# Units laid out in runs of 32, GRU weights split within LSTM steps, and the two halves of r*g made together

### Which function is being tuned?

```python
xW = jnp.einsum('ntd,dg->ntg', x, Wx) + b
def step(carry, xw_t):                       # LSTM, h0 = cond, c0 = 0
    prev_h, prev_c = carry
    a = xw_t + prev_h @ Wh
    i = sigmoid(a[:, :H]); f = sigmoid(a[:, H:2*H]); o = sigmoid(a[:, 2*H:3*H])
    g = tanh(a[:, 3*H:])
    next_c = f * prev_c + i * g
    next_h = o * jnp.tanh(next_c)
...
def step(h, xs):                             # GRU, h = 0 at first; vz, vr, vh = cond @ C + b
    xzt, xrt, xht = xs
    z = sigmoid(xzt + h @ U_z + vz)
    r = sigmoid(xrt + h @ U_r + vr)
    hh = tanh(xht + r * h @ U + vh)
    h_new = (1.0 - z) * h + z * hh
...
x = x + LSTM(x, cond, Wx, Wh, b)
out = x + GRU(cond, x, ...)
```

### What does the change do?

The 512 units are interleaved: group j now holds units 128k + 32j to 128k + 32j + 31 for k of 0 to 3. After the block transpose, partition p of chunk k is then unit 128k + p, so a weight chunk is 128 consecutive rows and is loaded by one transfer over 128 partitions in place of four over 32. Pieces of x, cond, biases and output shrink from 128 to 32 elements, and the matmuls' moving operand is read in runs of 32 elements. The first two LSTM products follow the split chunk by chunk. The splits of the GRU weights, and the sums of U's absolute values, move into steps 0 and 1. The low half of r*g is made right after its high half, ahead of h's product. GRU step 0 leaves out the products with its zero state. The chain of operations for a common scale is shortened.

```diff
...
-        return a[:, t:t + Q, :].rearrange("b t (j c) -> j b t c", j=J)
+        return a[:, t:t + Q, :].rearrange("b t (k j p) -> j b (t k) p", k=K, j=J)
...
             for j in range(J):
-                sp.dma_start(h_nat[rows(j), :], cond.rearrange("b (j c) -> j b c", j=J)[j]).then_inc(h0_in, 16)
+                sp.dma_start(h_nat[rows(j), :].rearrange("b (k p) -> b k p", k=K), cond.rearrange("b (k j p) -> j b k p", k=K, j=J)[j]
+                             ).then_inc(h0_in, 16)
 
             def load(t, r):
                 for j in range(J):
-                    sp.dma_start(x_nat[rows(j), r, :].rearrange("b (t c) -> b t c", t=Q), natural(x, t)[j]
+                    sp.dma_start(x_nat[rows(j), r, :].rearrange("b (n p) -> b n p", p=B), natural(x, t)[j]
                                  ).then_inc(x_in[r], 16)
 
-            def load_chunk(n, w, k, done):
-                for j in range(J):
-                    sp.dma_start(slab(n)[rows(j), :], w.rearrange("(j k p) n -> j k p n", j=J, k=K)[j, k]
-                                 ).then_inc(done, 16)
-
             def load_gate(n, w, done):
-                for j in range(J):
-                    sp.dma_start(by_gate(n)[rows(j), :, :], w.rearrange("(j k p) n -> j p k n", j=J, k=K)[j]
-                                 ).then_inc(done, 16)
+                sp.dma_start(by_gate(n), w.rearrange("(k p) n -> p k n", p=P)).then_inc(done, 16)
 
             load(0, 0)
             for k in range(K):
-                load_chunk(N_WX + k, wx, k, wx_in[k])
+                sp.dma_start(slab(N_WX + k), wx[P * k:P * k + P, :]).then_inc(wx_in[k], 16)
             load(Q, 1)
             for k in range(K):
                 if N_WH + k >= NS:
                     sp.wait_ge(wx_split, N_WH + k - NS + 1)
-                load_chunk(N_WH + k, wh, k, wh_in[k])
+                sp.dma_start(slab(N_WH + k), wh[P * k:P * k + P, :]).then_inc(wh_in[k], 16)
...
-                act.dma_start(term0[B * j:B * j + B, :, :],
-                              b0.rearrange("(o g j c) -> j o g c", o=1, g=GL, j=J)[j].to_broadcast([B, GL, P])
+                act.dma_start(term0[rows(j), :, :].rearrange("b g (k p) -> b (g k) p", k=K),
+                              b0.rearrange("(o n j p) -> j o n p", o=1, n=GL * K, j=J)[j].to_broadcast([B, GL * K, B])
...
+            act.wait_ge(scl_done, 1)
+            act.wait_ge(xT_done, 1)
+            nc.scalar.mul(x2T[:, 0, HI, :], xT[:, 0, :], a_x(0)).then_inc(x_hi, 1)
...
+                    if t == 0:
+                        for g in range(GG):
+                            act.wait_ge(u1_in[g], 16)
+                            total(u12[:, LO, :, g, :], by_gate(N_U + g), 2 * K + GG + g, u1_abs)
...
-            def common(a, b, c, w):
-
-                link(inverse(col["inv_a"], col[a], 0))
-                link(inverse(col["inv_b"], col[b], 0))
-                link(nc.vector.tensor_tensor(col["least"], col[a], col[b], ALU.min))
-                link(nc.vector.tensor_tensor(factors[:, c:c + 1], col["least"], col["inv_a"], ALU.mult))
-                link(nc.vector.tensor_tensor(factors[:, c + 1:c + 2], col["least"], col["inv_b"], ALU.mult))
-                link(inverse(col["inv_least"], col["least"], 0))
-                link(nc.vector.tensor_scalar(undo[:, w:w + 1], col["inv_least"], 2.0 ** -TOP, None, ALU.mult))
+            def common(n, w):
+
+                link(nc.vector.tensor_tensor(col["larger"], powers[:, n:n + 1], powers[:, n + 1:n + 2], ALU.max))
+                link(inverse(col["inv_larger"], col["larger"], 0))
+                nc.vector.tensor_scalar(undo[:, w:w + 1], col["larger"], 2.0 ** (-2 * TOP), None, ALU.mult)
+                link(nc.vector.tensor_scalar(factors[:, n:n + 2], powers[:, n:n + 2], col["inv_larger"], None, ALU.mult))
...
+            def split_w(g):
                 if g == 0:
                     link(hi_part(w12[:, HI, :, g, :], by_gate(N_W + g), col["a_w"]))
                 else:
                     dve.wait_ge(w1_hi, g)
                 lo_part(w12[:, LO, :, g, :], by_gate(N_W + g), col["a_w"], w12[:, HI, :, g, :]).then_inc(w1_split, 1)
 
-            def prepare(t):
-                if t == 0:
-                    dve.wait_ge(bias0_in, 16 * J)
+            def split_u(g):
+                if g == 0:
+                    link(hi_part(u12[:, HI, :, g, :], by_gate(N_U + g), col["a_u"]))
+                else:
+                    dve.wait_ge(u1_hi, g)
+                lo_part(u12[:, LO, :, g, :], by_gate(N_U + g), col["a_u"], u12[:, HI, :, g, :]).then_inc(u1_split, 1)
+
+            weight_scale(2, w1_abs, 2 * K, GG, "a_w", w1_scale)
+            split_w(0)
+            dve.wait_ge(bias0_in, 16 * J)
...
+            def before_step(t):
                 if t == 1:
                     weight_scale(3, u1_abs, 2 * K + GG, GG, "a_u", u1_scale)
-                    common("a_w", "a_u", 2, 1)
+                    common(2, 1)
                     gru_scales(0)
-                    for g in range(GG):
-                        if g == 0:
-                            link(hi_part(u12[:, HI, :, g, :], by_gate(N_U + g), col["a_u"]))
-                        else:
-                            dve.wait_ge(u1_hi, g)
-                        lo_part(u12[:, LO, :, g, :], by_gate(N_U + g), col["a_u"], u12[:, HI, :, g, :]
-                                ).then_inc(u1_split, 1)
+                    split_u(0)
+
+            def after_sums(t):
+                if t < 2:
+                    (split_w, split_u)[t](1)
                 if t == LAG:
                     dve.wait_ge(bias1_in, 16 * GG * J)
                     dve.wait_ge(cond_ps, 1)
                     link(nc.vector.tensor_tensor(term1[:], ps_c[:, 0:GG * P], term1[:], ALU.add))
 
+            def after_cell(t):
+                if t < 2:
+                    (split_w, split_u)[t](2)
...
                     hi_part(rg2T[:, HI, :], rgT[:], a_g(r_s)).then_inc(rg_hi, 1)
+                    dve.wait_ge(rg_hi, s + 1)
+                    lo_part(rg2T[:, LO, :], rgT[:], a_g(r_s), rg2T[:, HI, :]).then_inc(rg_lo, 1)
                 if lstm:
...
                     lo_part(h2T[:, LO, :], hT[:, n % 2, :], a_h(r_h), h2T[:, HI, :]).then_inc(h_lo, 1)
                 if gru:
-                    dve.wait_ge(rg_hi, s + 1)
-                    lo_part(rg2T[:, LO, :], rgT[:], a_g(r_s), rg2T[:, HI, :]).then_inc(rg_lo, 1)
                     nc.vector.scalar_tensor_tensor(keep[:], zr[:, 0:P], 1.0, g_nat[:], ALU.subtract, ALU.mult
...
-            steps = [(a, b, k) for a, b in PASSES for k in range(K)]
-
-            def product(bank, c0, c1, moving, still, first, last, opens, closes):
+            by_pass = [(a, b, k) for a, b in PASSES for k in range(K)]
+            by_chunk = [(a, b, k) for k in range(K) for a, b in PASSES]
+
+            def product(bank, c0, c1, moving, still, first, last, opens, closes, steps=by_pass):
 
                 for a, b, k in steps[first:last]:
                     for j in range(J):
-                        mm = nc.tensor.matmul(bank[B * j:B * j + B, c0:c1].rearrange("p (g c) -> p g c", c=P),
+                        mm = nc.tensor.matmul(bank[B * j:B * j + B, c0:c1].rearrange("p (n c) -> p n c", c=B),
                                               still(a, k), moving(b, k, j),
                                               start=opens and (a, b, k) == steps[0],
                                               stop=closes and (a, b, k) == steps[-1], skip_group_check=True)
                 return mm
 
+            def as_split(bank, moving, still, split, opens, closes):
+
+                for k in range(K):
+                    pe.wait_ge(split, k + 1)
+                    mm = product(bank, 0, GL * P, moving, still, 3 * k, 3 * k + 3, opens, closes, by_chunk)
+                return mm
+
             def wx_of(b, k, j):
-                return wx2[:, b, k, :].rearrange("p (g j c) -> p j g c", g=GL, j=J)[:, j]
+                return wx2[:, b, k, :].rearrange("p (n j c) -> p j n c", j=J, c=B)[:, j]
 
             def wh_of(b, k, j):
-                return wh2[:, b, k, :].rearrange("p (g j c) -> p j g c", g=GL, j=J)[:, j]
+                return wh2[:, b, k, :].rearrange("p (n j c) -> p j n c", j=J, c=B)[:, j]
 
             def w_of(b, k, j):
-                return w12[:, b, k, :, P * j:P * j + P]
+                return w12[:, b, k, :, :].rearrange("p g (n j c) -> p j (g n) c", j=J, c=B)[:, j]
 
             def u_of(g0, g1):
-                return lambda b, k, j: u12[:, b, k, g0:g1, P * j:P * j + P]
+                return lambda b, k, j: u12[:, b, k, g0:g1, :].rearrange("p g (n j c) -> p j (g n) c", j=J, c=B)[:, j]
...
-            pe.wait_ge(wx_split, K)
             pe.wait_ge(x_lo, 1)
-            product(ps_l[0], 0, GL * P, wx_of, x_of(0, 0), 0, END, True, False)
+            as_split(ps_l[0], wx_of, x_of(0, 0), wx_split, True, False)
 
             def tick(t, n, i):
                 s, q, r = t - LAG, n % Q, n // Q
```

(96 more changed lines are left out.)

### What does the profiler show before the change?

How to read it: one execution, slowest core, us unless ns; L and a number is a source line. 1 busy time by engine, 2 the same in 40 slices (tenths; PEclk the granted TensorE clock), 3 DMA queues, 4 the chain that set the end, 5 groups by cost and what they waited for, 6 DMA issues and landing times.

```text
span 1313.2 us, 67770 instructions
## 1 busy us (share of the span) xinstructions
PE 1210.6 (92%) x30880; PEld 756.0 (58%) x30880; DVE 1037.6 (79%) x2969; ACT 344.8 (26%) x839; POOL 270.4 (21%) x520
## 2 busy tenths in 40 slices
PE   0157999999999999999999999999999999999995
PEld 0024666666666666666666666666666666666663
DVE  1757888888888888888888888888888888888875
ACT  3642222222222222222222222222222222222221
POOL 0001221222121212122212221222122212222211
PEclk9978999999999999999999999999999999999998
DMA  9890000000000000000000000000000000000000
GB/s 203 193 197 2 12 19 20 11 12 20 19 20 19 20 19 6 18 19 20 19 20 20 19 8 15 20 19 20 20 19 19 9 14 20 19 20 11 12 11 18
DMA packets 45215, 39.48 MB, mean 30 GB/s; under 512 B 5504, under 2 KB 39296, under 8 KB 43904
## 3 DMA queue, kind: packets, MB, share of 16 engines
q1 hardware_dynamic: 43776, 34.69, 12.1%
q10 hardware_dynamic: 1152, 0.46, 0.2%
HBM read 26.74 MB, written 8.39 MB: 27 GB/s over the span
## 4 chain that ended last, share of the span: by engine, by line
PE 72%; DVE 16%; issue 8%; DMA 2%; SPq 1%; ACT 1%; POOL 0%; DVEq 0%; POOLq 0%
PE ps_l L648 38%; PE ps_g L648 33%; DVE h2T L443 3%; DVE ig_fc L569 2%; DVE h2T L446 2%; DVE rgT L577 1%; DVE hT L586 1%; DVE rg L575 1%; DVE h_nat L582 1%; DVE rg2T L446 1%; DMA stage<-in_L_cond_Wx_dram 1%; DMA stage<-in_L_cond_Wh_dram 1%; PE ps_bound L681 1%; SPq L227 1%; DMA stage<-in_L_cond_W_dram 0%
## 5 line engine op out<-in xcount | busy, mean ns | idle before, releaser
L648 PE MATMUL ps_l<-wh,h2T 128*32 128x512 f16 x6144 | 359.6, 384 | 26.9 <-DVE h2T L443 21.0
L648 PE MATMUL ps_l<-wx,x2T 128*32 128x512 f16 x6144 | 355.3, 380 | 12.8 <-DVE x2T L446 12.8
L648 PE MATMUL ps_g<-w,y2T 128*32 128x384 f16 x6144 | 294.6, 327 | 0.0
L648 PEld LDWEIGHTS ps_l<-wh,h2T 128*32 128x32 f16 x6144 | 165.4, 98 | 185.6 <-DVE h2T L443 21.9
L648 PEld LDWEIGHTS ps_l<-wx,x2T 128*32 128x32 f16 x6144 | 164.7, 97 | 154.3 <-issue 14.8
L648 PEld LDWEIGHTS ps_g<-w,y2T 128*32 128x32 f16 x6144 | 155.6, 97 | 78.1 <-issue 0.3
L648 PE MATMUL ps_g<-u,g2T 128*32 128x256 f16 x6144 | 191.6, 274 | 3.3 <-DVE g2T L443 3.3
L305 POOL TENSOR_TENSOR yT<-xT,hT 128x128 f32<-128x128 f32 x128 | 58.4, 456 | 632.4 <-DVE hT L586 624.9
L648 PEld LDWEIGHTS ps_g<-u,g2T 128*32 128x32 f16 x6144 | 164.8, 97 | 35.5 <-DVE g2T L443 7.2
L449 DVE SCALAR_TENSOR_TENSOR gates<-ps_l,sc,term 128x128 f32<-128x128 f32 (+1 forms) x256 | 112.1, 480 | 58.6 <-PE ps_l L648 56.2
L373 ACT ACTIVATE tg_cell<-gates 128x128 f32<-128x128 f32 x128 | 39.6, 309 | 360.0 <-DVE gates L449 360.0
(11 more groups left out here) (82 smaller groups left out, 997.3 us busy)
## 6 DMA issues: line engine op xcount, KB each, us to landing
x_nat<-in_x_dram SPq DMA_DIRECT2D x128, 64.0 KB, 2.1
out_dram<-o_nat SPq DMA_DIRECT2D x128, 64.0 KB, 1.8
stage<-in_L_cond_Wx_dram SPq DMA_DIRECT2D x16, 256.0 KB, 10.2
stage<-in_L_cond_Wh_dram SPq DMA_DIRECT2D x16, 256.0 KB, 12.7
stage<-in_L_cond_W_z_dram SPq DMA_DIRECT2D x4, 256.0 KB, 10.9
stage<-in_L_cond_W_r_dram SPq DMA_DIRECT2D x4, 256.0 KB, 13.3
stage<-in_L_cond_W_dram SPq DMA_DIRECT2D x4, 256.0 KB, 4.3
stage<-in_L_cond_U_z_dram SPq DMA_DIRECT2D x4, 256.0 KB, 6.7
```

Of the source, the lines that this page charges most:

```text
L648: mm = nc.tensor.matmul(bank[B * j:B * j + B, c0:c1].rearrange("p (g c) -> p g c", c=P), still(a, k), moving(b, k, j), start=opens and (a, ...
```

### How fast was the old version?

| | before |
|---|---|
| time, median of 3 (range) | 1310.66 us (1309.85 to 1312.08) |
| profiled execution: time / span | 1315.17 / 1313.2 us |
| TensorE matmul, busy | 1210.6 us, 92% |
| VectorE, busy | 1037.6 us, 79% |
| ScalarE, busy | 344.8 us, 26% |
| GpSimd, busy | 270.4 us, 21% |
| DMA packets, MB | 45215, 39.48 |

### Did it help?

The edit saved 2.8% of the run time.

| | before | after |
|---|---|---|
| time, median of 4 (range) | 1311.32 us (1309.85 to 1312.08) | 1275.72 us (1272.15 to 1276.00) |
| ratio, with 95% interval | | 0.9724 (0.9704 to 0.9743) |
| profiled execution: time / span | 1315.17 / 1313.2 us | 1272.15 / 1270.4 us |
| TensorE matmul, busy | 1210.6 us, 92% | 1192.7 us, 94% |
| VectorE, busy | 1037.6 us, 79% | 1042.5 us, 82% |

The kernel became 2.76% faster, 35.6 us by the medians. The profiled execution of before is 4 us slower than its median, that of after 4 us faster, so the two spans differ by 42.8 us. A split of the gain read from these two traces is therefore 7 us too large in sum.

What follows compares the result with a forecast made beforehand. The prediction took TensorE and its waits, or VectorE's serial chain, to bound the steps, and loading the start. From 1310.7 us it took 10 us for the steps and 20 us for the start: 1281 us, range 1260 to 1302.

Steps and rivals of the forecast that it cites:

- 10 us for the steps: Recurrence: making r*g's low half earlier saves about 0.25 us in two steps of four, net about 0.08 us a step, 126 steps.
- 20 us for the start: Loading up to W: 11.5 MB from 200 to 300 GB/s saves about 20 us; split placement gains and small pieces cancel.
- The step read as set by VectorE: Profiled 9.54 us step: product with U begins 0.2 us after g's high half, so VectorE's serial chain sets the step.
- VectorE's chain did grow: In the other two steps of four, VectorE's chain may grow by 0.1 us, as the low half waits for its high half.
- The floor of a step: TensorE's work in a recurrence step, about 9.06 us, from 1,792 columns' worth at 2.59 us per 512-column product.
- h had slack: On TensorE h's product comes after r*g's and half of y's, so h's delay was taken to be hidden.
- The rate rose by half: Weight loading in the start: transfers over 128 partitions move perhaps half as much again as the 222 GB/s before.
- The 128-byte pieces: Smaller pieces of x, cond and biases, guessed to take back the few microseconds gained by splitting GRU weights inside steps 0 and 1.
- The way to the other side: Matmul operands in runs of 32 stream 5% slower: 58 us lost against 30 gained, ending at 1339 us; slower given 0.08.

### Why was the prediction right, and where a step of it missed?

The change made the kernel 35.6 us faster, 1311.3 to 1275.7 us, where about 30 us had been forecast (1281 us, range 1260 to 1302). Two causes carry nearly all of it: TensorE no longer waits for the low half of r*g, and weights are loaded by transfers over 128 partitions. With the low half of r*g alone put back behind h's chain, the changed kernel lost 17 of these microseconds. With the weights alone brought again by transfers of 32 partitions, it lost 17 as well. Putting the weight splits together again cost 5 us. (The three add up to a little more than the gain; each is uncertain by 2 to 4 us.) That the sum of the forecast came out close is in part luck: its two terms, 10 us for the steps and 20 us for the start, were both too small, and one of its readings was wrong.

**The steps: 10 us forecast, 18.6 us by the traces, 17 us by the run.** The mechanism was as predicted: TensorE stood waiting for the low half of r*g, and the move took the wait away. The mis-sized term is how many steps it helps. It was forecast that two steps in four fall by 0.25 us each, while the other two are set by VectorE's serial chain and may grow by 0.1 us. In fact three steps fell and none grew: 9.43 to 9.21 us, 9.35 to 9.12 us and 9.25 to 9.11 us. In the last of these no gap was listed before, but its load for r*g took 0.97 us in place of 0.83 us, which is a wait too short to be listed by itself.

**The step read as set by VectorE was set by TensorE.** It takes 9.54 us before and after. Because its product with g begins 0.2 us after g's high half is ready, the prediction took VectorE's chain for its limit. But TensorE's own work in that step is 9.53 us: the 9.11 us of the others, and 0.42 us more for two small products that give the scale of the next x. Two more figures speak against VectorE. Its chain, from the start of g's product to the end of the next g's high half, grew from 9.34 to 9.42 us in this step, and the step did not grow with it. And the product with g begins 2.59 us after h's product before and after the change (626.71 and 629.30 us, 631.84 and 634.43 us), as in the steps where nothing waits.

**VectorE's chain did grow by some 0.1 us, as forecast, and it cost little.** In the step in which VectorE also splits the next x it grew from 9.08 to 9.15 us, and there TensorE's product with g now comes 0.10 us late. Against TensorE's own 36.86 us in four steps (three of 9.11 us and one of 9.53 us) the kernel took 37.57 us before and takes 36.98 us now: some 0.7 us of waiting for r*g went, and 0.1 us of waiting for g has come. The weight loads' idle time for g rose from 7.2 us in all (18 times) to 25.7 us (62 times), but most of that is not lost: a gap of 0.27 us on the load's row costs nothing, one of 0.43 us costs 0.10 us. At 0.12 us in four steps the waits left are worth about 4 us of the run, an estimate from these four steps.

**The floor of a step was forecast at 9.06 us and measured 9.11 us.** Taking it from the columns and the 2.59 us of one product left out 0.05 us in each step, and in one step of four the 0.42 us of the two small products.

**h had slack, as forecast.** h's product follows r*g's and half of y's on TensorE; its halves are now 0.3 to 0.4 us later within the step, and no wait for h shows in the four steps read.

**The start: 20 us forecast, 23.9 us by the traces.** The rate rose by half, as forecast: from 10 to 40 us the queues moved 221 GB/s before and 331 GB/s after. But W landed only 14.5 us earlier, not 20, because the faster queue now runs into full staging slots and pauses. W's own transfer begins only when the first split of Wh is over, at 45.25 us, and from 40.5 to 45 us the queues moved next to nothing (4 and 0 GB/s in two slices of 2.25 us). The rest of the start gave more than was allowed for it. With transfers of 32 partitions kept, the changed kernel still reached the first full GRU step at 114.4 us against 121.9 us before. So 16.4 us of the start are the width of the transfers and 7.5 us all else in it. Of these about 3 us are the placing of the splits; the remaining 4 us (first products that follow the split chunks, products with a zero state left out, fewer operations for the scales) were not taken apart. In the direct comparison of the two traces about 1.2 us are the clock: ahead of h's product with Wh in step 2 TensorE had stood idle for 7.86 us before and 5.41 us after. That product then took 5.31 us before, at a granted clock of 0.50 (the lower of two levels, 1.2 GHz, throughout), and 4.12 us after, at 0.67 on average (the lower level for part of it). The 128-byte pieces were guessed to take a few microseconds back. In the first 6.8 us the queues moved 0.6 MB after against 0.9 MB before, which at the later rate is about 1 us.

**The way to the other side did not come.** Matmul operands in runs of 32 elements (64 bytes) stream as fast as in runs of 128 (256 bytes): 48 matmuls with 512 columns take 2.59 us in both traces. With the low half of r*g put back, four steps of the changed layout take 37.57 us, as the old layout does. The Trainium skill, "SBUF — State Buffer", section "Door 1: The DMA port swizzle", speaks of lines of 16 bytes in which two or more accesses are wanted for full bandwidth; runs of 64 bytes fill such lines, and the trace, with 2.59 us in both, agrees.

What the two traces don't settle is a difference of 7 us between the spans (42.8 us) and the medians (35.6 us), since the profiled executions lie on either side of their medians. The experiments' ratios don't depend on them.

### What carries over to other kernels?

Bring large loads in transfers that cover all 128 partitions, even if the layout of the data has to be rearranged for it. Here the matmuls then read runs of 64 bytes without loss; shorter runs were not tried. Where one engine runs its program in order, put the half-finished operand that another engine is waiting for ahead of work whose reader comes later, even if the chain behind it grows by a tenth of a microsecond. When counting which steps a wait holds, first add up the busiest engine's own work in each step, small products included, and take only what the step lasts beyond it as waiting. An operand that is ready shortly before its use is not a wait, and a gap on the row of weight loads is lost time only as far as the next product comes late.

### What did the runs show of the hardware?

The rate of a load follows the partitions that one transfer covers and not the number of transfers in flight: queued transfers of 32 partitions, four of which together cover all 128, gave 215 to 221 GB/s, and transfers over 128 partitions of the same 256 KB gave 300 GB/s on average. Transfers of 1 MB gave 331 GB/s. Both averages count the pauses in which the queue waited for a staging slot; in the fullest slices the rates were 357 to 393 and 388 to 459 GB/s.

Weight loads that wait don't delay the products at once: with 48 products of 512 columns ahead of them, a gap of 0.27 us on the loads' row left the next product at its time, and one of 0.43 us moved it by 0.10 us.

Unexpected was a gap on GpSimd that stands on the critical chain. From its timeline after the change:

```profile
67.40 0.35 POOL L279 PARTITION_ALL_REDUCE top<-raw  x1 [14.29 <-DVE raw L420]
74.65 0.44 POOL L299 TENSOR_TENSOR yT<-xT,hT 128x128 f32<-128x128 f32 x1 [6.89 <-issue]
```

The reduction over partitions has ended at 67.75 us and h's transpose, which the addition needs, at 63.9 us. Yet the addition begins at 74.65 us, 6.89 us later, with nothing shown that it waits for. Before the change the same pair has 7.54 us between 87.58 and 95.12 us. ScalarE's splits of U follow this addition's result, so the gap stands in the start of both kernels. The Trainium skill, "GPSIMD Engine Reference", section "2.1 Instruction dispatch", gives about 6 us without a visible instruction for the first call of a freshly loaded kernel. The two gaps here are of that size; that code is loaded in them was not tried.
